# Routing loads reordered, first normalising on ScalarE, unread wide matmuls in TensorE's waits, and a split last store

**Profile.** The page is one execution under the profiler, slowest core; times in us unless marked ns, Lnnn a source line. Parts: engine busy times, 40 slices in busy tenths (PEclk is TensorE's granted clock), DMA queues, the critical chain, the costliest instruction groups (busy, mean ns, idle before and its releaser), DMA issues.

```text
span 2873.0 us, 51332 instructions
## 1 busy us (share of the span) xinstructions
PE 2807.6 (98%) x17542; PEld 1577.9 (55%) x17542; DVE 2309.9 (80%) x2616; ACT 1467.3 (51%) x1844; POOL 2404.5 (84%) x1197
## 2 busy tenths in 40 slices
PE   6999999899999999999999999999999999999998
PEld 6445555455555555555555555555555555555554
DVE  7567887878888888888888888888888888888885
ACT  1577888564444444444444444444444444444443
POOL 2754444389999999999999999999999999999996
PEclk9999999899999999999999999999999999999999
DMA  9788777712111112121211121112111212121100
GB/s 366 280 286 272 249 253 250 240 40 48 36 46 38 47 38 50 35 48 37 50 36 48 37 50 36 47 37 50 36 48 37 50 36 48 37 50 35 49 12 25
DMA packets 132935, 252.22 MB, mean 88 GB/s; under 512 B 17178, under 2 KB 71322, under 8 KB 126755
## 3 DMA queue, kind: packets, MB, share of 16 engines
q1 hardware_dynamic: 123682, 218.67, 24.7%
q0 software_dynamic: 6144, 16.79, 1.9%
q10 hardware_dynamic: 2816, 13.11, 1.3%
HBM read 131.05 MB, written 117.44 MB: 86 GB/s over the span
## 4 chain that ended last, share of the span: by engine, by line
PE 92%; DVE 3%; ACT 2%; issue 2%; DMA 1%; POOL 0%; SPq 0%; ACTq 0%; DVEq 0%; POOLq 0%
PE s_bank L1059 30%; PE s_bank L1040 25%; PE a_bank L1024 8%; PE s_bank L1046 8%; PE s_bank L1097 4%; PE s_bank L716 4%; PE a_bank L701 3%; PE s_bank L546 2%; PE s_bank L1071 2%; PE s_bank L732 2%; PE s_bank L526 1%; DVE maxes L1163 1%; DMA y_rows<-work 1%; ACT probs L1135 1%; ACT acc L1141 1%
## 5 line engine op out<-in xcount | busy, mean ns | idle before, releaser
L1299 POOL TENSOR_TENSOR sums<-sums,probs 128x1024 f32<-128x1024 f32 x699 | 1773.6, 2537 | 67.4 <-POOL sums L1299 1.3
L1163 DVE TENSOR_REDUCE maxes<-a_bank 128x2 f32<-128x1024 f32 x1024 | 1203.2, 1226 | 131.0 <-PE a_bank L1024 130.8
L1135 ACT ACTIVATE probs<-s_bank 128x1024 f32<-128x1024 f32 x1024 | 1050.5, 1027 | 198.2 <-PE s_bank L1046 91.9
L1059 PE MATMUL s_bank<-probs,v_sb 128*64 128x512 f32 x4096 | 925.1, 594 | 0.2 <-ACT probs L1135 0.2
L1059 PEld LDWEIGHTS s_bank<-probs,v_sb 128*64 128x64 f32 x4096 | 286.3, 137 | 508.9 <-issue 478.4
L1145 ACT ACTIVATE o_raw<-s_bank 128x512 f32<-128x512 f32 x64 | 38.3, 599 | 1000.5 <-PE s_bank L1059 1000.5
L1046 PE MATMUL s_bank<-row_max,ones_row 64*128 64x512 f32 x2048 | 405.7, 390 | 0.0
L1040 PE MATMUL s_bank<-q_hl,k_first 64*128 64x512 f32 x2304 | 336.9, 396 | 1.5 <-ACT o_raw L1145 1.4
L1040 PE MATMUL s_bank<-q_hl,k_second 64*128 64x512 f32 x2304 | 336.0, 396 | 1.9 <-ACT probs L1135 1.8
L835 POOL TENSOR_TENSOR by_sin<-turned,sin_sb 128x512 f32<-128x512 f32 x124 | 158.2, 1276 | 210.3 <-ACT turned L767 201.0
L1040 PEld LDWEIGHTS s_bank<-q_hl,k_second 64*128 64x128 f32 x2304 | 192.6, 184 | 86.7 <-ACT probs L1135 64.1
(11 more groups left out here) (128 smaller groups left out, 2944.1 us busy)
## 6 DMA issues: line engine op xcount, KB each, us to landing
qk_scratch<-hi SPq DMA_DIRECT2D x128, 256.0 KB, 2.2
qk_scratch<-lo SPq DMA_DIRECT2D x128, 256.0 KB, 2.3
q_hl<-qk_scratch SPq DMA_DIRECT2D x192, 128.0 KB, 2.7
v_scratch<-v_half SPq DMA_DIRECT2D x16, 1024.0 KB, 4.8
v_sb<-v_scratch SPq DMA_DIRECT2D x64, 256.0 KB, 11.3
k_second<-qk_scratch SPq DMA_DIRECT2D x32, 512.0 KB, 8.9
k_first<-qk_scratch SPq DMA_DIRECT2D x28, 512.0 KB, 8.5
slot_rows<-zeros ACTq DMA_DIRECT2D x16, 640.0 KB, 11.5
```

Source lines behind the costliest of these rows:

```text
L1059: mm = nc.tensor.matmul(own(c, 0)[DH * u:DH * (u + 1), 0, :], v_sb[w][:, u, s, :], probs[:, 2 * s + u, :], start=(s == 0), stop=(s == KT - 1))
L1135: nc.scalar.activation(probs[:, 2 * s:2 * s + 2, :], own(c, s)[:, :, :], ACT.Exp, scale=SCALE).then_inc(exp_done, 1)
L1163: nc.vector.tensor_reduce(maxes[:, :, s // 4, s % 4:s % 4 + 1], a_bank[s % 2][:, :, :], AX.X, ALU.max).then_inc(max_done, 1)
L1299: nc.gpsimd.tensor_tensor(total[:, :, :], probs[:, 0:2, :] if n == 1 else total[:, :, :], term, ALU.add).then_inc(add_done, 1)
```

**Timings so far.**

- median of 3 runs: 2875.47 us (2875.03 to 2880.05)
- the profiled execution's own time: 2874.82 us
- its span: 2873.0 us
- mean granted TensorE clock: 0.993
- busy: TensorE, VectorE, ScalarE, GpSimd: 98%, 80%, 51%, 84%
- the chain that ended last, by engine: TensorE 92%, VectorE 3%, ScalarE 2%, DMA 1%
- clearing stores `slot_rows<-zeros`: 16 of 640 KB, 11.5 us to landing

**Reference program.**

```python
xn = _layernorm(x)
x = x + attn(xn) + ffn(xn)
# attn: h = layernorm(xn) * ln_scale + ln_bias
#       c_q = h @ w_down_q.T ; c_kv = h @ w_down_kv.T
#       q, k, v from the latents; rotary on q and k
#       softmax(q k^T / 8) v, then @ w_out.T, plus xn
# ffn:  logits = xn @ router_w ; top 2 ; softmax of the two
#       silu(gate) * up, down projection, weighted sum
```

**Patch.** The chunk loads of x go ahead of the weights, and each weight load goes where it is first used, with semaphores of its own. The first normalising moves from VectorE (subtract and multiply) to ScalarE (Identity with a scale and a bias, which VectorE makes in one small operation per chunk); ScalarE issues the clearing stores after it, and turns out a chunk after normalising the next. TensorE gets 13 matmuls of 512 columns, spread over the first seven chunks, whose results nobody reads. In the last group TensorE gets 22 further unread matmuls while it waits for the normalised output; the output is added and stored in two halves. The Exp table is loaded by a one-column activation before the first group's scores.

```diff
--- before.py
+++ after.py
@@ -108,6 +108,7 @@
     SCATTERS_BEFORE = [4, 14]
     VN = 2 * CT
     PICKS = 6
+    BUSY = [1, 0, 4, 3, 2, 2, 1]
     QUARTER = 4
     DOWN_BEHIND = [2, 4, 6]
     ZEROS = 5
@@ -124,6 +125,7 @@
         var_eps2 = m.sb("var_eps2", [P, TILES])
         rstd2 = m.sb("rstd2", [P, TILES])
         minus_half = m.sb("minus_half", [P, TILES])
+        shift1 = m.sb("shift1", [P, TILES])
         logits = m.sb("logits", [P, CT, E])
         router_sb = m.sb("router_sb", [P, KD, E])
         zeros = m.sb("zeros", [P, ZEROS * D])
@@ -147,6 +149,8 @@
         t_bank, c_bank, v_bank = banks[0:4], banks[4:6], banks[6:8]
 
         ident_in = m.sem("ident_in")
+        scales_in = m.sem("scales_in")
+        router_in = m.sem("router_in")
         weights_in = m.sem("weights_in")
         ahead_in = done.ahead_in
         tiles_in = m.sem("tiles_in")
@@ -158,6 +162,7 @@
         small1 = m.sem("small1")
         small2 = m.sem("small2")
         rstd1_set = m.sem("rstd1_set")
+        shift1_set = m.sem("shift1_set")
         rstd2_set = m.sem("rstd2_set")
         norm1 = m.sem("norm1")
         norm2 = m.sem("norm2")
@@ -202,17 +207,20 @@
 
             load(0)
             sp.dma_start(ident[:, :], identity).then_inc(ident_in, 16)
-            sp.dma_start(scale_sb[:, :], ln_scale).then_inc(ident_in, 16)
-            sp.dma_start(bias_sb[:, :], ln_bias).then_inc(ident_in, 16)
             load(1)
-            sp.dma_start(router_sb[:, :, :], router.rearrange("(k p) e -> p k e", p=P)).then_inc(weights_in, 16)
-            sp.dma_start(iota_sb[:, :], iota).then_inc(weights_in, 16)
             load(2)
+            sp.dma_start(router_sb[:, :, :], router.rearrange("(k p) e -> p k e", p=P)).then_inc(router_in, 16)
+            sp.dma_start(iota_sb[:, :], iota).then_inc(router_in, 16)
+            load(3)
+            sp.dma_start(scale_sb[:, :], ln_scale).then_inc(scales_in, 16)
+            sp.dma_start(bias_sb[:, :], ln_bias).then_inc(scales_in, 16)
+            sp.dma_start(earlier_sb[:, :], earlier).then_inc(weights_in, 16)
+            load(4)
             sp.dma_start(wdq_sb[:, :, :], wdq.rearrange("(k p) c -> p k c", p=P)).then_inc(weights_in, 16)
             sp.dma_start(wdkv_sb[:, :, :], wdkv.rearrange("(k p) c -> p k c", p=P)).then_inc(weights_in, 16)
+            load(5)
             sp.dma_start(wuv_sb[:, :], wuv).then_inc(weights_in, 16)
-            sp.dma_start(earlier_sb[:, :], earlier).then_inc(weights_in, 16)
-            for n in range(3, CHUNKS):
+            for n in range(6, CHUNKS):
                 load(n)
             sp.dma_start(qk_first[:, :, :], w_qk[0]).then_inc(ahead_in, 16)
             for n in range(CHUNKS):
@@ -259,13 +267,11 @@
                 dve.wait_ge(norm1, CT * (n + 1))
                 statistics(n, xn_all[:, tiles(n), :], moments2, var_eps2, small2)
 
-            def normalise1(n):
+            def shift(n):
 
                 dve.wait_ge(rstd1_set, n + 1)
-                for j in range(CT):
-                    t = CT * n + j
-                    nc.vector.tensor_scalar(xn_all[:, t, :], xn_all[:, t, :], moments1[:, t, 0:1], rstd1[:, t:t + 1],
-                                            ALU.subtract, ALU.mult).then_inc(norm1, 1)
+                nc.vector.scalar_tensor_tensor(shift1[:, tiles(n)], moments1[:, tiles(n), 0], -1.0, rstd1[:, tiles(n)], ALU.mult, ALU.mult
+                                               ).then_inc(shift1_set, 1)
 
             def normalise2(n):
 
@@ -365,11 +371,9 @@
             for n in range(CHUNKS):
                 if n + 1 < CHUNKS:
                     statistics1(n + 1)
-                if n == 0:
-                    dve.wait_ge(ident_in, 48)
-                normalise1(n)
+                shift(n)
                 if n == 1:
-                    dve.wait_ge(weights_in, 16 * 6)
+                    dve.wait_ge(router_in, 32)
                 if n > 1:
                     pick(n - 2)
                 if n == 2:
@@ -379,6 +383,7 @@
                 if n == 4:
                     statistics2(1)
                 if n == 5:
+                    dve.wait_ge(scales_in, 32)
                     scale_and_shift(0)
                 if n == 6:
                     normalise2(1)
@@ -406,6 +411,13 @@
             def clear(n):
                 act.dma_start(slot_rows.rearrange("(m p t) d -> m p (t d)", p=P, t=ZEROS)[n], zeros[:, :]).then_inc(cleared, 16)
 
+            def normalise1(n):
+
+                act.wait_ge(shift1_set, n + 1)
+                for t in range(CT * n, CT * (n + 1)):
+                    nc.scalar.activation(xn_all[:, t, :], xn_all[:, t, :], ACT.Identity, bias=shift1[:, t:t + 1], scale=rstd1[:, t:t + 1]
+                                         ).then_inc(norm1, 1)
+
             def turn_out(n):
 
                 need(act, routed, n - 1)
@@ -427,10 +439,14 @@
                                              ).then_inc(v_out, 1)
 
             act.wait_ge(zeros_set, 1)
+            nc.scalar.activation(ratio[:, 0:1], zeros[:, 0:1], ACT.Identity)
             for n in range(CHUNKS):
+                normalise1(n)
+                if n > 0:
+                    turn_out(n - 1)
                 clear(2 * n)
                 clear(2 * n + 1)
-                turn_out(n)
+            turn_out(CHUNKS - 1)
             latents(0, 0)
             act.wait_ge(gap_set, CHUNKS)
             nc.scalar.activation(ratio[:, :], gap[:, :], ACT.Exp).then_inc(ratio_set, 1)
@@ -501,6 +517,11 @@
                         mm = nc.tensor.transpose(banks[k][:, j * P:(j + 1) * P], src[:, j, k * P:(k + 1) * P], ident[:, :])
                     mm.then_inc(turned, 1)
 
+            def keep_busy(count):
+
+                for _ in range(count):
+                    nc.tensor.matmul(v_bank[0][:, :], ident[:, :], xn_all[:, 0:2, :].rearrange("p t d -> p (t d)"), start=True, stop=True)
+
             def turn1(n):
                 turn(n, xn_all[:, tiles(n), :], norm1, evac_x, t_bank[0:2], turned1)
 
@@ -546,18 +567,21 @@
                         nc.tensor.matmul(v_bank[j % 2][:, :], cT[:, 1, CH * n + j * P:CH * n + (j + 1) * P],
                                          wuv_sb[:, half * CH:(half + 1) * CH], start=True, stop=True).then_inc(v_done, 1)
 
-            pe.wait_ge(ident_in, 48)
+            pe.wait_ge(ident_in, 16)
             for n in range(CHUNKS):
                 turn1(n)
                 if n == 1:
-                    pe.wait_ge(weights_in, 16 * 6)
+                    pe.wait_ge(router_in, 32)
                 if n > 0:
                     router_logits(n - 1)
                 if n == 4:
                     turn2(0)
                 if n == 7:
                     turn2(1)
+                if n < len(BUSY):
+                    keep_busy(BUSY[n])
             router_logits(CHUNKS - 1)
+            pe.wait_ge(weights_in, 16 * 4)
             latents(0, 0)
             count_choices()
             pe.wait_ge(routed_out, CHUNKS)
@@ -893,6 +917,8 @@
         half_done = m.sem("half_done")
         add_done = m.sem("add_done")
         l_done = m.sem("l_done")
+        op_half = m.sem("op_half")
+        acc_half = m.sem("acc_half")
         rsum_set = m.sem("rsum_set")
         norm_done = m.sem("norm_done")
         op_done = m.sem("op_done")
@@ -997,10 +1023,14 @@
             for n in range(B * QC):
                 last = GROUPS // B * (n // QC + 1) - QC + n % QC
                 tiles = slice(CT * n, CT * (n + 1))
+                if n == B * QC - 1:
+                    tiles = slice(CT * n + CT // 2, CT * (n + 1))
+                    sp.wait_ge(acc_half, 1)
+                    sp.dma_start(out_t[:, CT * n:CT * n + CT // 2, :], acc[:, CT * n:CT * n + CT // 2, :]).then_inc(out_done, 16)
                 sp.wait_ge(acc_done3, last + 1)
                 sp.wait_ge(mixed, CHOICES * CT * (n + 1))
                 sp.dma_start(out_t[:, tiles, :], acc[:, tiles, :]).then_inc(out_done, 16)
-            sp.wait_ge(out_done, 16 * B * QC)
+            sp.wait_ge(out_done, 16 * (B * QC + 1))
 
         @block.tensor
         def _(pe):
@@ -1090,8 +1120,16 @@
                 i1, w = (i, (c - 1) // QC) if c > 0 else (i - 1, 1)
                 if (c - 1) % QC == 0:
                     pe.wait_ge(w_in[w], 16 * (i1 + 1))
+                ends = isinstance(g, int) and g == GROUPS
+                if ends:
+                    pe.wait_ge(max_done, KT * GROUPS)
+                    for u in range(22):
+                        head = slice(DH * (u % 2), DH * (u % 2 + 1))
+                        nc.tensor.matmul(a_bank[0][:, u % 2, :], q_hl[QC - 1][head, 0, 0:P], k_hl[1][head, 0, 0:CH], start=True, stop=True)
                 pe.wait_ge(norm_done, g)
                 for t in range(CT):
+                    if ends and t == CT // 2:
+                        mm.then_inc(op_half, 1)
                     for u in range(2):
                         q = P * t + DH * u
```

(9 more changed lines are left out.)

**Forecast.** The prediction took VectorE and TensorE in turn to bound routing up to about 70 us; 11 us of normalising off VectorE plus 4 us of earlier first load gave -15 us, hence 2860 us, between 2852 and 2871.

**Effect.** New time over old: 1.0132, so slower.

The changed kernel takes 2915.07 us (median of 4 runs, 2912.16 to 2916.99) against 2876.2 us before (also the median of 4 runs): a ratio of 1.0132, 95% interval 1.0114 to 1.0149. It is some 39 us slower, where 2860 us were forecast. The profiled execution has a span of 2913.5 us and a mean granted clock of 0.982 (before 2873.0 us and 0.993).

The account below looks back on a forecast made before the run.

Parts of the forecast that it names:

- everything behind the routing stage as untouched but for the last store: Behind routing: work starts from the counted choices; only the end was considered, at zero, and no attention-loop term was counted.
- The gain of the routing stage: Routing stage, up to about 70 us: ends earlier, by -11 - 4 = -15 us.
- 11 us for normalising off VectorE: Routing stage: normalising moves from VectorE to ScalarE, 8 x 1.38 = 11.0 us saved.
- 4 us for an earlier first load: Start of the kernel: clearing stores come after the first normalising, so the first load lands an estimated 4 us sooner.
- VectorE as the limit once the clock rises: Routing stage, from around the third chunk: a chunk needs about 2.6 us of TensorE, so VectorE alone binds.
- a ScalarE that is mostly idle: Routing stage: ScalarE, mostly idle, takes over the 11.0 us of normalising.
- The price of the unread matmuls: Routing stage: thirteen unread matmuls cost at most 13 x 0.81 = 10.5 us at TensorE's lower level.
- they raise the clock: Routing stage: the unread matmuls should raise TensorE's clock around the third chunk, to about 2.6 us per chunk.
- an earlier end of routing pass nearly whole: Behind routing: latents, values and scatters start from the counted choices, so the 15 us gain passes through nearly whole.
- the prediction's case for a slower kernel: Routing and tail: clock not raised, TensorE binds, delayed clears hold up scatters, tail overruns; about 2882 us, slower 0.05.
- The end was about as forecast: Kernel's end: halved add saves about 0.6 us, 22 unread matmuls may cost as much; counted as zero.

**Why the prediction was wrong.**

**The main cause: the change moved ScalarE's attention loop in its instruction stream.** The forecast of 2860 us took everything behind the routing stage as untouched but for the last store; no instruction of the attention loop changes. That step failed: the kernel took 2915.1 us, and the loop alone lost 47.4 us. The loop's body, 8 groups of attention, runs six times and so jumps back five times. The added activations put the loop's start 34 ScalarE instructions later, and at each of the five jumps back ScalarE now stands still for 7.0 to 8.2 us after only two instructions, on top of a first wait of 2.4 to 3.1 us that stays. From jump to jump the loop takes about 297 us instead of 287.3 us; measured between the end of the first round and the end of the sixth, the kernel loses 47.4 us there.

These runs show that it is the position: the old kernel with nothing but 34 idle ScalarE instructions ahead of the loop took 2923.4 us instead of 2876.0 us, with a wait of 7.82 us behind the same two instructions. With 17 it took 2899.1 us, and the wait came 17 instructions later, after four exponentials. The changed kernel with 8 more such instructions took 2867.5 us, with no second wait. The position of the stall is thus tied to a fixed point of the code, and what it costs depends on how much work stands between the jump and that point: about nine exponentials, one every 1.16 us, hide it; four leave 3.3 us at the first jump; none leave 7.7 us.

The traces tie the wait to a fetch of instructions, the loading of the engine's next code from memory, by the moment at which it ends. ScalarE's sequencer waits for no semaphore, and two packets of 8 KB of an instruction queue move just ahead of the next instruction: at the first jump of the changed kernel they start at 1139.8 and 1140.3 us, the later one ends at 1141.0 us, and the instruction comes at 1142.39 us. At all fifteen such waits of the three kernels that have them (the changed one and the old one with 34 and 17 more instructions), ScalarE goes on 1.39 to 1.44 us after the later packet's end. In the three kernels without the wait the same two packets come too, the later one ending 7.9 to 10.5 us after the jump, while exponentials run. The Trainium skill, "Runtime: NRT & Kernel Launch", section "Instruction fetch mechanics", says that code is fetched in blocks of 256 instructions, ahead and in sequence, and that a taken branch whose target is no longer held must fetch before it goes on. The trace agrees with that on the first wait, of 2.4 to 3.2 us at every jump of every kernel here. The page calls the crossing of a block mostly hidden; here it was exposed for 7.7 us where it follows the jump at once.

**TensorE's clock makes each stall dearer than its gap.** After the stall the granted clock is at its lower level (0.50, 1.2 of 2.4 GHz), and the first six matmuls take 1.65 us instead of 0.96 us. The windows of the changed kernel around the first jump (length, busy us and count of TensorE, its weight loads, VectorE, ScalarE and GpSimd, then granted clock, DMA share, GB/s):

```profile
1135.00:1139.00 4.00, 0.50 (x5) 0.06 (x1) 1.23 (x1) 0.00 (x0) 0.99 (x1) 0.66 1.04 225
1139.00:1143.00 4.00, 0.00 (x0) 0.00 (x0) 0.00 (x0) 0.52 (x1) 0.00 (x0) 0.50 0.88 180
1143.00:1147.00 4.00, 3.45 (x18) 2.80 (x20) 0.90 (x1) 2.44 (x3) 2.43 (x2) 0.56 0.92 258
```

TensorE is idle for 8.06 us there, and a round grows by 9 to 10 us. Over the five jumps it idles 43.0 us instead of 8.2 us, which is 34.8 of the 47.4 us. It then works at the lower level for 19.8 us in all; with a pair of matmuls at 0.43 us instead of 0.23 us, I estimate that this costs some 9 us. The remaining 3 to 4 us are not accounted for.

**The gain of the routing stage was forecast at 15 us, and its two terms do not add up as forecast.** Its 11 us for normalising off VectorE and 4 us for an earlier first load rested on VectorE as the limit once the clock rises. The first load did come earlier (7.9 us instead of 11.2 us), and VectorE did lose that work; but with all of this and without the unread matmuls the counting of the choices ended at 71.54 us, against 71.66 us before. The forecast gave the normalising to a ScalarE that is mostly idle and did not count that ScalarE then stands in each chunk's path. Without the unread matmuls, two chunks took 14.1 us on the chain (29.68 to 43.78 us): 5.2 us of TensorE at its lower level, 6.2 us of VectorE and 2.6 us of ScalarE, which normalises, issues clearing stores and copies; TensorE waited 7.7 us for ScalarE's copies, where in the old kernel it waited 7.0 us for VectorE once it had begun. With the unread matmuls the counting ended at 62.0 us, a gain of 9.6 us, and at 63.5 us in the kernel with the loop shifted. How much of that the clock would give alone, with the normalising left on VectorE, was not run.

**The price of the unread matmuls was mis-sized.** The forecast had them at 10.5 us at most, by taking a pass for a matmul: the row of four wide matmuls from which it took 0.81 us holds two matmuls of two passes each. (The four at 71.66 us, which the prediction calls the same, are four others of the same shape.) So the 13 matmuls are 26 passes, and wholly at the lower level they would cost 26 x 0.81 = 21 us. TensorE was busy with them for 14.9 us, and the sum of 15 us had neither this price nor a gain from them as a term. That they raise the clock came true: a chunk then took 0.87 + 1.71 = 2.6 us of TensorE, as forecast. But the clock did not stay up from the third chunk on: the granted clock was 0.79 between 28 and 32 us, after TensorE had idled for 2.8 us, and 0.50 between 56 and 60 us.

**Not all of the gain passed through.** The forecast let an earlier end of routing pass nearly whole. The slots were ready 9.6 us sooner (68.74 instead of 78.38 us), but GpSimd's first scatter came only at 71.15 us instead of 78.69 us. In its program order the scatters wait for the clearing stores, and in the trace's DMA events the last of these lands at 70.3 us (66.2 us before). So the delayed clears, one part of the prediction's case for a slower kernel, held the scatters up by 2.4 us; its other parts, a clock that does not rise and an overrun at the end, did not come. At the first jump of the attention loop the changed kernel was 5.7 us ahead. In the trace of the kernel with the loop shifted the clears landed at 69.5 us, ahead of the slots at 70.2 us, and at the first jump it was 9.3 us ahead; how much passes differs between these two executions.

**The end was about as forecast.** From the last round's end to the end of the span it takes 298.0 us instead of 299.2 us, where no gain was counted; no run takes that end apart.

In sum, for the two profiled executions: 5.7 us gained ahead of the loop, 47.4 us lost in it and 1.2 us gained behind it give the 40.5 us by which the span grew. Freed of the loop's shift, the same change makes the kernel 0.4% faster (2867.5 us, ratio 0.9964, 0.9950 to 0.9978). That this lies in the forecast range, 2852 to 2871 us, is in part luck: the gain is 8.5 us where 15 us were counted, and without the unread matmuls, which are in neither term of the sum, 5.5 us of it are gone (2873.0 us).

**What to carry to other kernels.**

Where a kernel has a rolled loop, adding instructions to an engine ahead of it can cost more than it saves: look at what each engine does in the first microseconds behind every jump back, and at a wait whose releaser is "issue" there. If such a wait stands a few instructions behind the jump, shift the loop's code by a few idle instructions of that engine (eight gave back 48 us here) before judging the change itself. And count a matmul's passes in the rows before pricing it.

**What was not expected of the hardware.**

- ScalarE's jump back of a loop of 426 instructions costs ScalarE 2.4 to 3.2 us in all six kernels, wherever the code starts. TensorE still has work for part of that: in the old kernel it idled 1.4 to 2.0 us at each jump.
- TensorE has waits of its own with the releaser "issue", up to 1.0 us at each jump, in the two kernels that have the unread matmuls of the routing stage and in none of the other four. These matmuls lengthen TensorE's own code ahead of the loop; whether its position is the cause was not tried. With the loop shifted they are still there, and a round takes 287 us.
- The second wait is longer than the first, 7.0 to 8.2 us in the changed kernel, though its two packets take only 0.6 to 0.7 us each at the first jump. It coincides with the loads of the next keys and values: the DMA share is 1.04 and 0.88 in the two windows above. Whether the fetch waits behind these loads was not tried.
- In the changed kernel the granted clock fell to 0.50 at 54.2 us although TensorE's records show it busy without a gap from 46.0 us on, with matmuls of 16 columns and transposes before that stretch.
- The granted clock reads 1.00 through the routing stage of the kernel before, where the same matmuls take 1.9 times as long as later. In that trace the first record of the granted clock is at 69.23 us, just where the matmuls get faster (in the changed kernel at 16.68 us); ahead of the first record, durations tell what the column does not.
